# First-choice expert tiles handed out in two parts, 32 blocks and 18 blocks

## What was changed

The batches become 16, 16 and 18 blocks. The first 32 blocks get tiles of their own: 40 for them, 26 for the last 18 blocks, so 66 first-choice tiles in place of 56, and 61 pairs in all. The expert stage begins when the first 32 blocks have been scattered. The gating of the last batch, its scatters and the second part of the table of tiles are done in the first ten steps of the expert stage, beside the scatters of the second choice, whose pace is changed as well. The ring of first-choice rows has 4 buffers in place of 6, and that of `hT` 2 in place of 4. The functions `choose` to `cover` are moved out of the node-update block, otherwise nearly unchanged.

```diff
-BATCHES = (8, 8, 5, 4)
+BATCHES = (8, 8, 9)
+TA = 2 * (BATCHES[0] + BATCHES[1])
-PACE = (2, 4, 4, BK)
+PACE = (2, 4)
 XC = 2 * -(-((N + X * (P - 1)) // P) // 2)
-XT = K2 * XC
+XA = 2 * -(-((TA * NB + X * (P - 1)) // P) // 2)
+XC1 = XA + 2 * -(-(((BK - TA) * NB + X * (P - 1)) // P) // 2)
+XT = XC1 + XC
...
-        RS0 = 6
+        RS0 = 4
-        USTEPS = batches[-1][3] + 6
+        USTEPS = batches[-1][3] + 1
...
+            if t0 == TA:                                   # in place()
+                link(v.memset(was[:, X - 1:X], float(XA)))
+                link(v.memset(xroom[:, 0:X], 0.0))
...
+                        if m == first + 6 and b == 1:      # VectorE, node update
+                            dve.wait_ge(xtab_ps, 1)
+                            v.tensor_scalar(tabrow[0:1, PADT:PADT + 32], ps[0:1, 6, P:P + 32], float(D), None,
+                                            ALU.mult).then_inc(xtab_in, 16)
...
-        RX, RY, RH = 8, 4, 4
+        RX, RY, RH, RT2 = 8, 4, 4, 2
+        SIDE = (4, 4, 4, 4, 4) + (0,) * 5
+        ROWB = 4
         def beside(m):
             def before(m):
-                return 0 if m == 0 else min(RS + 4 * (min(m, LY) - 1) + 3 * max(m - LY, 0) // 2, BK)
+                return min(sum(SIDE[:m]) + 2 * max(m - len(SIDE), 0), BK)
             return range(before(m), before(m + 1))
+        def late_rows(m):
+            def before(m):
+                return TA + min(3 * max(m - ROWB, 0), BK - TA)
+            return range(before(m), before(m + 1))
+        last_batch = batches[-1][0:3]
...
                     if m == 0:                             # SyncE
                         for q in range(RS0):
-                            sp.wait_ge(first_out[q], 16 * len(range(q, BK, RS0)))
+                            sp.wait_ge(first_out[q], 16 * len(range(q, TA, RS0)))
+                    if m == XPA:
+                        for q in range(RS0):
+                            sp.wait_ge(first_out[q], 16 * len(range(q, BK, RS0)))
...
                 for m in range(XP + LY):                   # GpSimd
-                    if m > 0 and beside(m):
+                    if m > 0 and (beside(m) or late_rows(m)):
                         pool.wait_ge(xs_tr, m + 1)
+                    for t in late_rows(m):
+                        pool.wait_ge(row_ready, t + 1)
+                        pool.wait_ge(base_ready, t + 1)
+                        pool.indirect_dma_start(xsd[0], bass.IndirectOffsetOnAxis(ap=xposi[:, 0, t:t + 1], axis=0),
+                                                ts0[:, t % RS0], None).then_inc(first_out[t % RS0], 16)
                     for i in beside(m):
                         route(i)
...
-                    for i in beside(m):                    # VectorE
-                        route(i)
+                    if m == 0:
+                        for i in beside(0):
+                            route(i)
+                        choose(*last_batch)
+                        count(*last_batch)
                     a = m - L1                             # hb, then y, then row numbers
...
+                    if m == 2:
+                        place(*last_batch)
+                    if m == 3:
+                        seat(*last_batch)
+                    if m == 4:
+                        cover(last_batch[0])
+                    if m == 5:
+                        dve.wait_ge(xtab_ps, 2)
+                        v.tensor_scalar(tabrow[0:1, PADT + 32:PADT + P], ps[0:1, 6, P + 32:2 * P], float(D), None,
+                                        ALU.mult).then_inc(xtab_in, 16)
+                    for t in late_rows(m):
+                        r = t % RS0
+                        wait(dve, first_out[r], 16 * (t // RS0))
+                        v.tensor_scalar(ts0[n_, r, 0:D], agg[n_, t, :], mv3[n_, t:t + 1, 1], mv3[n_, t:t + 1, 0], ALU.mult, ALU.add)
+                        v.tensor_copy(ts0[n_, r, D:XW], idgate[n_, 0, t, :]).then_inc(row_ready, 1)
+                    if m > 0:
+                        for i in beside(m):
+                            route(i)
...
+                        for t in late_rows(m.c):           # ScalarE
+                            r = t % RS0
+                            act.wait_ge(slots_ready, len(batches))
+                            wait(act, first_out[r], 16 * (t // RS0))
+                            nc.scalar.activation(ts0[n_, r, XW:XB], agg[n_, t, :], ACT.Identity, bias=mv3[n_, t:t + 1, 0],
+                                                 scale=bscale[n_, t:t + 1]).then_inc(base_ready, 1)
```

More of the change, by code:

```diff
@@ L82 @@
 XD = 8
-assert XT + 16 <= P and TAILS % 2 == 0
+assert XT <= P and XA >= 32 and TAILS % 2 == 0
 class Step:
@@ L166, in gnn_moe_kernel @@
         wcd = nc.dram_tensor("edge_weight_column", (3, D), bf16).ap()
-        xsd = [nc.dram_tensor("first_choice_tokens", (XC * P + BK * (P - NB), XB), f32).ap(),
+        xsd = [nc.dram_tensor("first_choice_tokens", (XC1 * P + BK * (P - NB), XB), f32).ap(),
                nc.dram_tensor("second_choice_tokens", (XC * P + BK * (P - NB), XW), f32).ap()]
@@ L1206, in step @@
                                 sp.dma_start(xsd[k][g * P:(g + 1) * P, :], padd[d:d + P, 0:(XW if k else XB)]).then_inc(xpads_out, 16)
+                        if isinstance(m.it, int) and 0 <= j < XC1 - XC:
+                            g = XC + j
+                            d = g % XD * P
+                            sp.dma_start(xsd[0][g * P:(g + 1) * P, :], padd[d:d + P, 0:XB]).then_inc(xpads_out, 16)
                     SKIP = 6
                     rest = list(range(SKIP // 2)) + list(range(n_tails // 2, XC))
-                    assert n_tails - 12 * XD >= len(rest)
+                    assert n_tails - 12 * XD >= max(len(rest), XC1 - XC)
                     pipeline(sp, n_tails, 0, 2 * XD, step)
@@ L1544, in routed @@
             n = 0
-            for b, t0, t1, first in batches:
+            for b, t0, t1, first in batches[0:2]:
                 n = max(n, min(n + PACE[b] * max(m - first - 5, 0), t1))
-            return BK if m >= USTEPS else n
+            return TA if m >= USTEPS else n
         RS = 8
@@ L1551, in gnn_moe_kernel @@
         ts_spare = sem("ts_spare")
[L1552 to L1566, removed]
+        assert at[0] <= MSG - RS0 * XB
+        ts0 = work[:, MSG - RS0 * XB:MSG].rearrange("p (r w) -> p r w", r=RS0)
+        left = [past_tab + XK * TM * j for j in range(3)]
+        assert left[2] + XK * TM <= WORK - 4 * D
+        taken, slot, past = (work[:, a:a + XK * TM] for a in left)
+        onex = wcut(XK * TM)
+        tri2, ones2 = (wcut(P) for _ in range(2))
+        xcnt = wcut(XK)
+        xtiles = wcut(XK)
+        xtilesi = wcut(XK).bitcast(i32)
+        xover = wcut(XK)
+        xnew = wcut(XK)
+        xend = wcut(XK)
+        xjump = wcut(XK)
+        xbase = wcut(XK)
+        xcmp = wcut(XK)
+        state = wcut(5 * XK, "p (s e) -> p s e", s=5)
         xroom, xopen, xcover = state[:, 0], state[:, 1], state[:, 2]
         xtop = [state[:, 3], state[:, 4]]
[L1569 to L1574, removed]
+        xtab = wcut(1)
+        xjumps = [wcut(XK) for _ in range(2)]
+        pidx = wcut(K2)
+        xposf = wcut(K2 * BK, "p (k t) -> p k t", k=K2)
+        bscale = wcut(BK)
+        iox = wcut(XK)
         assert at[0] <= tab_at, at[0]
@@ L1593, in gnn_moe_kernel, with link, by_expert, shift_logits @@
         xtab_in = sem("xtab_in")
+        v = nc.vector
+        tk_made = [0]
+        def link(ins):
+            tk_made[0] += 1
+            ins.then_inc(tk, 1)
+            v.wait_ge(tk, tk_made[0])
+        def by_expert(a, t0, t1):
+            return a[n_, 0:XK * (t1 - t0)].rearrange("p (e t) -> p e t", e=XK)
+        def shift_logits(b, t0, t1):
+            v.wait_ge(lg_ready, t1 // 2)
+            link(v.tensor_reduce(out=m1[n_, t0:t1], in_=lg[n_, t0:t1], axis=AX.X, op=ALU.max))
+            v.tensor_tensor(lg[n_, t0:t1], lg[n_, t0:t1], m1[n_, t0:t1].unsqueeze(2).to_broadcast([NB, t1 - t0, X]),
+                            ALU.subtract).then_inc(sh_ready, 1)
@@ new lines, in choose, with wide @@
+        def choose(b, t0, t1):
+            c = slice(t0, t1)
+            def wide(a):
+                return a[n_, c].unsqueeze(2).to_broadcast([NB, t1 - t0, X])
+            iow = iox[n_, 0:X].unsqueeze(1).to_broadcast([NB, t1 - t0, X])
+            v.wait_ge(ex_ready, b + 1)
+            link(v.tensor_reduce(out=rsum[n_, c], in_=pr[n_, c], axis=AX.X, op=ALU.add))
+            link(v.reciprocal(rsum[n_, c], rsum[n_, c]))
+            link(v.tensor_tensor(pr[n_, c], pr[n_, c], wide(rsum), ALU.mult))
+            for top, oh in ((m1, oh1), (m2, oh2)):
+                link(v.tensor_reduce(out=top[n_, c], in_=pr[n_, c], axis=AX.X, op=ALU.max))
+                link(v.tensor_tensor(cand[n_, c], pr[n_, c], wide(top), ALU.is_lt))
+                link(v.scalar_tensor_tensor(out=cand[n_, c], in0=cand[n_, c], scalar=float(X), in1=iow,
```

(151 more changed lines are left out.)

19 lines of the change are left out of this document (removed).

## The program it belongs to

```python
logits = tokens.astype(jnp.float32) @ router_w.astype(jnp.float32).T
probs = jax.nn.softmax(logits, axis=-1)
rw, re = jax.lax.top_k(probs, TOP_K)                       # TOP_K = 2
rw = rw / jnp.maximum(rw.sum(-1, keepdims=True), 1e-12)
combine = zeros.at[jnp.arange(N)[:, None], re].set(rw)
out = tokens
for e in range(8):
    h = jax.nn.gelu(tokens @ w1[e] + b1[e], approximate=False)
    out = out + combine[:, e:e + 1] * (h @ w2[e] + b2[e])
```

## The kernel as it stood

| | us |
|---|---|
| median of 3 runs | 2541.68 (2541.35 to 2542.19) |
| profiled execution: time | 2536.77 |
| profiled execution: span | 2535.0 |
| PE busy over the span | 2378.6 (94%) |
| DVE busy | 1895.1 (75%) |
| POOL busy | 1356.1 (53%) |

### Profiler output for the unedited kernel

One profiled execution on the slowest core, in us unless ns is written; L12 is line 12 of the kernel. 1 busy time (PEld: TensorE's weight loads), 2 busy tenths in 40 slices (PEclk: granted clock), 3 DMA queues, 4 the chain that ended last, 5 costly groups with the idle time before them and its releaser, 6 DMA issues. The chain is left out here.

```text
span 2535.0 us, 59274 instructions
## 1 busy us (share of the span) xinstructions
PE 2378.6 (94%) x14203; PEld 2019.3 (80%) x14204; DVE 1895.1 (75%) x6238; ACT 1717.8 (68%) x5994; POOL 1356.1 (53%) x1356
## 2 busy tenths in 40 slices
PE   6999998799999999999999999999999989629996
PEld 3888886588888888888888888888888878528886
DVE  8888884577777777777777777777777758856553
ACT  7787786677777777777777777777777646623432
POOL 2377777555555555555555555555555211567576
PEclk8999999899999999999999999999999999759998
DMA  7111112433333333333333333333346462357675
GB/s 173 56 34 36 34 36 69 120 103 103 99 101 107 100 101 107 99 101 102 106 99 102 106 100 101 107 99 101 105 128 110 59 202 86 138 184 214 200 122 63
DMA packets 153997, 267.22 MB, mean 105 GB/s; under 512 B 35152, under 2 KB 103342, under 8 KB 151779
## 3 DMA queue, kind: packets, MB, share of 16 engines
q0 software_dynamic: 64656, 147.39, 21.9%
q1 hardware_dynamic: 89245, 118.71, 17.2%
HBM read 215.87 MB, written 75.13 MB: 115 GB/s over the span
## 5 line engine op out<-in xcount | busy, mean ns | idle before, releaser
L1222 POOL DMA_INDIRECT work<-dst_half,stage_i x848 | 811.4, 957 | 749.5 <-PE ps L1431 579.3
L1414 PE MATMUL ps<-W2c,work 128*128 128x256 f32 x3392 | 802.3, 379 | 0.0
L1414 PEld LDWEIGHTS ps<-W2c,work 128*128 128x128 f32 x3392 | 612.0, 190 | 70.7
L1248 DVE TENSOR_TENSOR agg<-agg,ps 125x256 f32 x848 | 352.7, 416 | 255.3 <-PE ps L1431 247.5
L1355 ACT ACTIVATE work<-ps 128x512 f32<-128x512 f32 x424 | 252.1, 595 | 352.1 <-PE ps L1431 351.9
L1431 PE MATMUL ps<-work 128*125 128x256 f32 x1696 | 435.2, 379 | 1.3 <-ACT work L1376 1.3
L1370 ACT ACTIVATE work<-work 128x256 f32<-128x256 f32 x848 | 340.9, 403 | 51.2 <-DVE work L1275 50.3
L1328 DVE SCALAR_TENSOR_TENSOR work<-ps,work,b2c 128x256 f32<-128x256 f32 x848 | 367.8, 474 | 0.0
L1405 PE MATMUL ps<-ablk,work 128*128 x2544 | 350.0, 274 | 15.4 <-DVE work L1296 9.6
L1362 ACT ACTIVATE work<-work 128x256 f32<-128x256 f32 x848 | 340.8, 406 | 0.3
L1405 PEld LDWEIGHTS ps<-ablk,work 128*128 128x128 bf16 x2544 | 250.1, 98 | 98.5 <-issue 17.3
(11 more groups left out here) (324 smaller groups left out, 3231.7 us busy)
## 6 DMA issues: line engine op xcount, KB each, us to landing
work<-tile_sources SPq DMA_DIRECT2D x106, 250.0 KB
work<-dst_half,stage_i POOLq DMA_INDIRECT x848, 2.8
first_choice_tokens<-pad_rows SPq DMA_DIRECT2D x100, 128.5 KB
work<-first_choice_tokens SPq DMA_DIRECT2D x28, 258.0 KB, 3.5
work<-second_choice_tokens SPq DMA_DIRECT2D x28, 258.0 KB, 3.1
work<-first_choice_tokens SPq DMA_DIRECT2D x28, 256.0 KB, 3.2
second_choice_tokens<-pad_rows SPq DMA_DIRECT2D x100, 64.5 KB
update_node_half<-work SPq DMA_DIRECT2D x25, 250.0 KB, 2.2
```

The costliest lines, as they stand in the source:

```text
L1222: pool.indirect_dma_start(bg[:, r, u, :], None, dstd, bass.IndirectOffsetOnAxis(ap=stage_i[:, c:c + 1], axis=0)).then_inc(gath[r], 16)
L1248: v.tensor_tensor(d, d, ps[0:NB, (7, 0)[a.mod(2)], u * D:(u + 1) * D], ALU.add).then_inc(agg_add, 1)
L1414: last = t_.matmul(ps[:, 5 + s, u * D:(u + 1) * D], sT[:, a.mod(RT), u, k], W2c[:, k], start=(k == 0), stop=(k == KC - 1))
```

## Forecast, written ahead of the run

The prediction took the kernel as bound first by GpSimd, issuing scatters one by one, later by TensorE. Its terms, -27 + 22 + 10, gave about 5 us slower: 2547 us, range 2531 to 2560.

## Measured

The kernel now needs 0.74% more time.

The changed kernel takes 2557.91 us (median of 4 runs, 2555.17 to 2565.95) against 2541.82 us before: a ratio of 1.0074, 95% interval 1.0062 to 1.0086, so about 19 us slower; the two medians are 16 us apart, and the ratio is what is used below. Slower was the likelier forecast, but by 5 us, not by 19. The profiled executions have spans of 2555.8 and 2535.0 us, 20.8 us apart, and the traces say where that lies.

The account below looks back on a forecast made before the run.

Parts of the forecast that it names:

- The expert steps begin 27 us earlier: Start of the expert stage: only blocks 0 to 31 needed, first transposes at 2230.5 in place of 2257.78, 27 us earlier.
- Five added pairs at 4.33 us are 22 us: Expert steps on TensorE: padding takes first-choice tiles from 56 to 66, five more pairs at the steady 4.33 us, 22 us.
- The first ten steps lose 12 us, less 2 that TensorE gets back: Expert steps' first ten: GpSimd's 44 scatters take 56 us against TensorE's 42.6; 12 us lost, less 2 for less idling.
- the coupling that the forecast named beside the sum: First ten expert steps: the late blocks' gating on VectorE and the four-deep ring couple the engines; no separate size given.
- The 2 us of credit: First ten expert steps: 2 us taken off the 12 us loss because TensorE idles less.
- From step 11 on TensorE keeps its 4.33 us: Expert steps behind the first ten: steady 4.33 us a pair, with 0 change forecast for steps 10 to 28.
- The larger tile buffer costs nothing before the expert stage: Start to the end of the edge stage: not stated in the prediction, whose sum has 0 change there.
- The strongest way named for the other side: First expert steps: later rings absorb GpSimd's lag, fill loses nothing, scatters 16 to 31 end sooner; about 2534 us; faster 0.29.

## Afterwards

### Why the prediction was wrong

The direction, slower, was right, and its size was not: the kernel is 0.74% (0.62 to 0.86) slower, about 19 us where 5 were forecast. The main cause of the outcome is that the two costs of the handing out, extra padding and extra work beside the expert steps, outweigh the earlier start. In the traces (20.8 us apart) the start gains 25.3 us, the five added pairs cost 21.7, the late rows and their gating cost 9.5 in the first ten steps, GpSimd's queue costs 11.1 in the next eighteen, and the edge stage ends 3.8 later.

Point by point:

- The expert steps begin 27 us earlier: right. Before, the first expert transposes stood 222.3 us behind the last segment matmul of the edge stage, after it 197.0, 25.3 less. Counted from the start of the span they begin 21.5 us earlier, as the edge stage itself ended 3.8 later. From the scatter of block 16 to that of block 31 it is 20.2 us, before 20.0, in spite of the shorter ring, and from there to the first transposes 7.6 us (forecast 8.45).
- Five added pairs at 4.33 us are 22 us: right. From step 28 to the end the changed kernel takes 21.7 us more. With the last five pairs left out it took 2539.0 us, 0.9999 (0.9989 to 1.0008) of the kernel before.
- The first ten steps lose 12 us, less 2 that TensorE gets back: right as a sum, 9.5 us (52.0 against 42.6), and partly by luck. The forecast set GpSimd's 44 scatters, 56 us, against TensorE's steps. GpSimd took 64.4 us for them, from 2235.51 to 2299.89, and ended 11.6 behind, so that lag was carried on in place of being waited out. TensorE lost its time by the coupling that the forecast named beside the sum: it waited 4.9 us for the table of tiles at the end of the gating, and 5.2 us for ScalarE, which waited for the four-deep ring of late rows. With the late first-choice rows left out, scatters and preparation, these steps took 45.4 us, and the wait for the table stayed, 5.4 us. The 2 us of credit were not measured apart.
- From step 11 on TensorE keeps its 4.33 us: this is the step that failed. The forecast put GpSimd's whole load into the first ten steps and never priced the fifteen behind them, where the new pace gives it four scatters a step, 4 x 1.27 = 5.07 us against 4.33. The kernel before gave it 3.5 while it had second-choice rows to scatter, 4.45 us, and had only 14 of the 50 left at step 10; here the late rows pushed them back, and 30 were left. GpSimd entered this stretch 11.6 us behind TensorE, hardly more than in the kernel before (10.5). But there the lag grew only to 12.0 by the last of these scatters, and here it was 17.7 by step 18, where TensorE began to stall: steps 10 to 28 took 89.5 us in place of 78.4. Of these 11.1 us, 7.0 are TensorE's waits, and 3.3 are matmuls at a granted clock of 0.52 to 0.56 right behind the two long waits. With the 30 scatters of this stretch left out they took 78.35 us and the kernel 2549.1 us, 10 us less. With the 30 scatters kept but their rows narrowed to 16 words they still took 88.05 us, at a lower DMA share (0.56 for 0.70): the queue, not the bytes. The Trainium skill, "Perfetto Trace Analysis", section "DMA Instruction — SWDGE (GPSIMD)", says that the profiled end of such an instruction is the end of descriptor generation, not of the data movement. The traces agree: 985 ns for rows of 16 words and 989 ns for rows of 258, while the landing fell from 3.1 to 2.2 us.
- The larger tile buffer costs nothing before the expert stage: this was not said, but the sum needs it, and it fell too. The ten stores of pad rows that the added tiles need stand at the end of the edge stage. Put alone into the kernel before they cost 0.25% (0.15 to 0.35), 6 us; VectorE then waited 5.5 us for tile weights and the DMA share from 1960 to 2000 us rose from 0.84 to 0.99. In the traces of the changed pair this is 3.8 us; it varies much, as another trace with the same ten stores lost nothing in that window at a share of 1.01.

The strongest way named for the other side was that GpSimd's lag is absorbed by the later buffers. They did absorb it for eight steps, but the lag kept growing at the pace of four scatters a step. Even without the late rows, with GpSimd only 7.1 us behind at step 10, the two second-choice scatters a step made the eighteen steps 83.5 us long. A slower pace of the second choice behind step 10 was not run. What is also open is how much of the stores' cost comes from their place: moved to the start of the edge stage they left a ratio of 1.0052 (1.0035 to 1.0069), which overlaps that of the changed kernel.

### What to carry to other kernels

When work is moved beside a pipeline, count the instructions of the engine that takes it for every step until its schedule ends, not only for the steps where the new work stands: the buffers hold its lag for a while, but the lag grows at every step in which it needs longer than the bottleneck, and shrinks only where it needs less. Handing out in parts rounds each part up to whole tiles for every expert, and each added pair of tiles costs a full step of the bottleneck, besides the stores that prepare it. Stores that nothing seems to wait for can still delay the loads beside them.

### What was not expected of the hardware

GpSimd's time for a scatter of 128 rows was the same for rows of 64 and of 1032 bytes: 985 and 989 ns. Ten stores of 257 KB, put where the DMA share was already 0.84, made VectorE wait 5.5 us for a load of 6 KB. By how much they delay the stage differs from execution to execution: its last matmul stood between 2036.59 and 2044.79 us in five traces of the same edge stage. A wait of TensorE can cost more than its length: behind waits of 3.59 and 2.63 us the next eight matmuls took 3.37 and 3.67 us at a granted clock of 0.56 and 0.52, and 1.99 us behind one of 1.01 in the run without the late rows.
